# Waiting for the landing of gather a-6 before gather a is issued, in a fused two-layer kernel on eight cores

### Which function is being tuned?

```python
x = x + _L0_conv_ref(_gn(x), ...)
# second layer, on _gn(x):
proj    = einsum('bchw,oc->bohw', x, Wc) + bc
flows   = einsum('bchw,koc->kbohw', x, Woff) + boff      # K = 4 displacements a pixel
weights = softmax(einsum('bchw,kc->bkhw', x, Wwt) + bwt, axis=1)
vgrid   = base + flows                                   # where each head looks
feats   = vmap(lambda g: grid_sample_bilinear_zeros(proj, g))(vgrid_scaled)
out     = einsum('kbohw,bkhw->bohw', feats, weights)
x = x + out
```

### Which lines change?

Before gather a is issued, GpSimd waits until gather a-6 has landed. Places, order, sizes and all consumers stay as they are.

```diff
                 FLOW_BANK = (1, 2, 0)
                 PE_SUM, TURNED, PROJECT = (4, 5), (6, 7), (2, 3)
+                IN_FLIGHT = 6
...
                             for t in range(tiles.start, tiles.stop):
                                 for k in range(HEADS):
                                     a = place_of(t, k)
+                                    if a >= IN_FLIGHT:
+                                        pool.wait_ge(landed[a - IN_FLIGHT], 16)
                                     nc.gpsimd.indirect_dma_start(places[a], None, table,
                                                                  bass.IndirectOffsetOnAxis(ap=index[:, t, k:k + 1], axis=0)) \
                                         .then_inc(landed[a], 16)
```

### What does the profiler show before the change?

One profiled execution on the slowest core, in us unless ns is written; L12 is line 12 of the kernel. 1 busy time (PEld: TensorE's weight loads), 2 busy tenths in 40 slices (PEclk: granted clock), 3 DMA queues, 4 the chain that ended last, 5 costly groups with the idle time before them and its releaser, 6 DMA issues.

```text
span 346.9 us, 4457 instructions; the slowest of 8 cores (327.9 to 346.9 us)
## 1 busy us (share of the span) xinstructions
PE 260.7 (75%) x1413; PEld 203.4 (59%) x1413; DVE 255.6 (74%) x518; ACT 205.2 (59%) x366; POOL 145.5 (42%) x145
## 2 busy tenths in 40 slices
PE   0047979879989969999999999966496300099995
PEld 0013558657757638778888888854393200089984
DVE  2649999999995943769998989989646200189993
ACT  3534478789976756988989898933307400036630
POOL 6993264625431001134646454456077777000000
PEclk9996999989999988999999999996555855579999
DMA  7999573313201012105677768676769999993111
GB/s 184 304 292 327 191 198 87 92 31 89 64 2 45 3 33 70 40 17 163 211 223 210 225 183 248 214 275 244 242 205 291 325 328 315 329 314 118 32 31 32
DMA packets 35605, 59.21 MB, mean 171 GB/s; under 512 B 3355, under 2 KB 25662, under 8 KB 35454
## 3 DMA queue, kind: packets, MB, share of 16 engines
q1 hardware_dynamic: 26366, 32.84, 28.5%
q0 software_dynamic: 9216, 26.09, 27.0%
HBM read 38.66 MB, written 20.25 MB: 170 GB/s over the span
## 4 chain that ended last, share of the span: by engine, by line
PE 39%; issue 13%; DVE 12%; ACT 1%; DVEq 0%; ACTq 0%
PE ps L1320 18%; PE ps L1301 5%; PE ps L1426 4%; PE ps L1355 4%; DVE wq L1138 3%; PE ps L1404 2%; DVE stats L1011 1%; PE ps L1341 1%; DVE wq L1135 1%; DVE v L1004 1%; PE ps L1451 1%; DVE sums L1148 1%; DVE wq L1144 1%; PE ps L1329 1%; PE ps L1287 1%
## 5 line engine op out<-in xcount | busy, mean ns | idle before, releaser
L1320 PE MATMUL ps<-wq,s_ring 128*128 128x256 f32 x288 | 69.3, 386 | 0.1
L931 POOL TENSOR_TENSOR xs<-xs,v 128x512 f32<-128x512 f32 x34 | 43.7, 1303 | 47.0 <-DVE v L1004 46.8
L1320 PEld LDWEIGHTS ps<-wq,s_ring 128*128 128x128 f32 x288 | 55.2, 195 | 7.9 <-issue 0.9
L574 ACT ACTIVATE a_ring<-xs,small 128x768 f32<-128x768 f32 x48 | 47.2, 1024 | 6.1 <-DVE mns L420 2.2
L381 DVE BATCH_NORM_STATS2 stats<-xs 128x6 f32<-128x512 f32 x36 | 22.3, 680 | 12.7 <-DMA xs<-in_x_dram 12.7
L968 DVE TENSOR_TENSOR s_ring<-sq_ring,ps 128x512 f32<-128x512 f32 x36 | 24.1, 682 | 7.9 <-ACT ps L1179 6.8
L1261 ACT ACTIVATE stage<-ident,weights 128x128 f32<-128x128 f32 x63 | 19.6, 389 | 16.3 <-PE ps L1452 13.2
L976 DVE TENSOR_REDUCE row_max<-ps 128x16 f32<-128x512 f32 x36 | 24.6, 684 | 5.3 <-PE ps L1320 5.2
L643 PE MATMUL ps<-pick_mask 128*128 128x512 bf16 x37 | 12.7, 498 | 20.5 <-DMA group<-const_group 20.5
L1437 PE MATMUL ps<-ident,sums 128*128 128x128 f32 x18 | 3.9, 298 | 31.1 <-issue 30.4
L581 ACT ACTIVATE v<-ps,small 128x512 f32<-128x512 f32 x36 | 22.7, 683 | 7.1 <-PE ps L636 7.1
(11 more groups left out here) (173 smaller groups left out, 633.5 us busy)
## 6 DMA issues: line engine op xcount, KB each, us to landing
table<-stage SPq DMA_DIRECT2D x72, 256.0 KB, 2.9
xs<-in_x_dram SPq DMA_DIRECT2D x11, 768.0 KB, 16.1
syn_ring<-const_syn POOLq DMA_DIRECT2D x18, 192.0 KB, 4.3
syn_ring<-in_x_dram POOLq DMA_DIRECT2D x8, 256.0 KB, 3.1
ana<-const_ana SPq DMA_DIRECT2D x1, 1736.0 KB, 6.7
high_ring<-in_x_dram POOLq DMA_DIRECT2D x6, 256.0 KB, 3.2
out_dram<-own SPq DMA_DIRECT2D x9, 128.0 KB, 1.8
xs<-in_x_dram SPq DMA_DIRECT2D x1, 512.0 KB, 19.8
```

What stands on the lines that cost most here:

```text
L574: S.activation(a_ring[i % RING][:, :], xs[:, t, j * QCH:(j + 1) * QCH], ACT.Abs, scale=column(scale)[:, t:t + 1], bias=column(bias)[:, t:t ...
L931: nc.gpsimd.tensor_tensor(xs[:, cb, here], xs[:, cb, here], v[:, cb, here], ALU.add) \
L1320: m = T.matmul(o, s2_ring[n % 2][kb][:, i * P:(i + 1) * P], wq[:, kb, :], start=False, stop=kb == CB - 1, skip_group_check=True)
```

### What were the times without the change?

| quantity | before |
|---|---|
| time, median of 3 runs | 348.63 us |
| profiled execution, span of the slowest core (core 7) | 346.9 us |
| spans of the eight cores | 327.9 to 346.9 us |
| VectorE, TensorE, GpSimd busy on core 7 | 74%, 75%, 42% of the span |
| core 7, last of the 36 gathers issued | 294.4 us |
| core 7, 280 to 284 us: DMA share, rate | 0.98, 330 GB/s |
| core 7, 280 to 284 us: VectorE, TensorE, ScalarE busy | 0 us |
| core 7, DMA share 312 to 316 us, 316 to 320 us | 0.62, 0.17 |

### What happened to the run time?

New time over old: 0.9495, so faster.

The changed kernel takes 330.95 and 331.17 us in two of its five runs, against a median of 349.07 us before (five runs): ratio 0.9495, 95% interval 0.9468 to 0.9523, about 17.6 us less.

The account below looks back on a forecast made before the run. The prediction took die 1's four cores, held by a 27.3 us hole behind queued gathers, to bound the kernel. A gain of 17 us (one fetch) or 7 us (two) was taken as 14 off 348.6: 335 us, 80% range 329 to 348.

Parts of the forecast that it names:

- The bound: Kernel's end: set by the four cores of die 1, about 16 us longer than die 0, with a 27.3 us hole on core 7.
- The cause of the hole: Core 7 after tile 0's partial sum: a DMA fetch, most likely its next instructions, stands behind the pile of gathers for 27.3 us.
- The pile as the lever: Gathers queued: the pile grows to 10 or more; limited to six, the wait would be some 9.6 us.
- The size: Die 1's end: 17 us earlier with one fetch, 7 us with two in succession; 14 us taken off 348.6.
- the case priced at 330 us: Core 7: one fetch only, the 27.3 us hole becomes 10 us, so it ends 17 us earlier, where the gathers bind as well.
- The limit from the other side: Gather stage: 36 gathers at 1.6 us need 58 us from 250, so the end can't come before about 328.
- The cost: Gather rate: nothing lost if six gathers cover the shortest landing, 9.6 us against 4.8 us.
- The way to no gain: Hole on core 7: comes from full DMA engines as such, stays 27 us, plus some GpSimd waits: 349 us.

### Why was the prediction right, and where a step of it failed?

**The bound.** The prediction said that the end is set by the four cores of one die, and read the reason from core 7, where VectorE, TensorE and ScalarE stand still for 27.3 us at the join of tile 0. Right: the join's wait on that core went from 27.3 to 1.9 us and the kernel from 349.07 to 331 us. On two of the four cores the stop comes in two parts (11.6 and 17.3 us, 18.6 and 9.0 us). In the profiled execution after, it is the other die that lacks part of its semaphore records, the mark of the die that was hit, and its cores wait only 1.8 to 2.2 us at this place too.

**The cause of the hole.** The prediction read it as something fetched by DMA, most likely instructions, that stands in line behind the pile of gathers (those issued and not yet served). This is the step that failed; what held is that the stop depends on the pile. What came late, on core 7, was the update of the semaphore `combined`: TensorE's last matmul of tile 0 was over at 271.0 us, its increment is recorded at 302.15, VectorE started at 302.25. On core 0, without the hole, the same three instants are 269.04, 269.06 and 269.15 us. No instruction fetch is recorded on core 7, which had the hole, between 232 and 307 us, so none ended it; and on core 0, with the DMA engines just as full, the record of a fetch of 16 KB at 269.2 us is 1.4 us long, and neither TensorE nor VectorE stood still for more than 1.8 us from 264 to 276 us. The Trainium skill, "DMA: Bandwidth & Descriptors", section "Queues, rings and completion order", says that a DMA engine takes turns between the queues that have work, packet by packet. By that rule a fetch need not wait for the pile. The trace agrees as far as its 1.4 us go; when the fetch was asked for is not recorded.

**The pile as the lever.** Shown. Varying only how many gathers may be outstanding gave 334.75 us at four, 331.83 at six, 348.0 at twelve and 351.44 with no limit on one chip, and 337.04 at eight against 349.36 with no limit on another. Spacing the issues to 1.6 us with twelve small memsets and no wait at all gave 329.94 and 332.70 us in two runs, so it is not the waits as such; the short pile does it. Nor is it the slower pace alone: with a limit of twelve one core of the hit die issued a gather every 1.59 us from 281.5 us on, the same pace, while the pile stood at 9, and only 5 or 6 semaphore updates were recorded there in 4 us until about 298. The main cause of the gain of 17.6 us is therefore that a pile of 3 to 5 queued gathers, where there were up to 11.5, lets one die's cores get their semaphore updates on time.

**The size.** The prediction priced the remaining wait as the pile, 9.6 us for one fetch behind six gathers, and took 14 us off, to 335 us. The term was too large: what remains before that instruction is 1.9 us, and 1.7 to 2.5 us on all cores, close to the 1.7 to 1.9 us of the cores that had no hole before. That the case priced at 330 us (27.3 less 10) lies beside the measured 331 is luck in the sum: the wait shrank by 25 us and not by 17, and the gathers set the end. The limit from the other side, 36 gathers at about 1.6 us from 250 us on and an end near 328, was right: all cores now end at 325.2 to 329.4 us, two late tiles are 7.65 us apart where they were 4.58, and waits for gathers hold 16% of the chain of work that ends last, where they held none before.

**The cost.** The prediction held that six outstanding keep the rate. Right: 325 GB/s from 264 to 304 us after, 321 before, on core 7. Its reason, that the gathers allowed must cover the shortest landing of 4.8 us, is too weak: four gathers of 1.6 us cover it too, and with four the rate fell to 284 GB/s and the kernel was 3 us slower than with six. Counted by data served, mostly 2 to 3 of those four were queued; the others, it seems, had been served and not yet reported, or their successor was being prepared.

**The way to no gain.** The prediction named one: that full DMA engines as such make the hole. They are as full after (share 1.00) and there is none.

**Left open.** Why the updates come late, and which part of the chip holds them, no trace here shows; nor is the lateness of the other updates measured, since most of those on the hit die have no record. A high pile is not enough: in the profiled execution of the kernel before, core 0 on die 0 had a pile of 11.4, all its landings recorded and no hole. What picks the die is open too. The holes were always on the cores of one die, die 1 in the profiled execution of the kernel before and die 0 in those with limits of twelve and eight and with three memsets.

### What carries over to other kernels?

When several engines go idle together while a stream of GpSimd gathers keeps the DMA engines full, look up when the semaphore that ends the wait was incremented and when its instruction ended; if those lie microseconds apart, limit the gathers in flight before touching the compute. Choose the limit from both sides, by runs: high enough to keep the rate (four cost 3 us here), low enough to keep updates moving (eight cost about 5, on another chip). A limit by count is sturdier than a pace, which has to be tuned to the service time.

### What did the runs show of the hardware that was not expected?

- An increment by TensorE reached VectorE 31 us after the matmul that carries it, on a core whose DMA engines ran at 321 GB/s like those of others; updates were recorded some 0.7 us apart for about 40 us, and 408 of the 576 landing increments of that core have no record. Missing records are no proof of a stop, as cores with six gathers outstanding lack 131 to 209 of them and never stood still for more than 2.5 us. The Trainium skill, "DMA: Bandwidth & Descriptors", section "Anatomy of one DMA — SWDGE (gpsimd) path", gives about 100 ns for the semaphore update of a DMA once its data is confirmed. No run here measures that step by itself; the increment measured here was an engine's, and 31 us late.
- GpSimd went on issuing through the hole at one gather every 1.21 us: it had no semaphore to wait for.
- Twelve one-column memsets take 0.42 to 0.44 us on GpSimd, three 0.17, so a pace made of them needs to be measured.
- Landing takes 10.2 us in the median with six outstanding (core 7), against 17.1 us with no limit on core 0, at nearly the same rate (325 against 314 GB/s): the rest was standing in line.
